# An attention plus routed feed-forward layer: maxima split on GpSimd, PSUM read in output order, all tiles normalised on VectorE, routing over 128 partitions, choosing in fewer steps

**Trace summary.** The page is one execution under the profiler, slowest core; times in us unless marked ns, Lnnn a source line. Parts: engine busy times, 40 slices in busy tenths (PEclk is TensorE's granted clock), DMA queues, the critical chain, the costliest instruction groups (busy, mean ns, idle before and its releaser), DMA issues.

```text
span 230.8 us, 3576 instructions; the slowest of 8 cores (227.0 to 230.8 us)
## 1 busy us (share of the span) xinstructions
PE 198.0 (86%) x1161; PEld 98.1 (43%) x1165; DVE 159.2 (69%) x459; ACT 134.0 (58%) x285; POOL 76.2 (33%) x120
## 2 busy tenths in 40 slices
PE   6576997888899999899998999899888898998940
PEld 6122662333232333233433332322335677887830
DVE  3036598886978696887868885016698359587994
ACT  0242321536477677777788678799119987575321
POOL 1042190332908113025440245317645311113142
PEclk9778899999999999999999999999999999999996
DMA  5924196220652752010011100321200000001012
GB/s 75 228 73 142 45 241 152 60 77 1 183 139 74 251 229 46 13 47 4 0 33 27 48 0 3 53 67 30 46 1 1 0 3 0 23 3 47 0 45 68
DMA packets 14604, 14.88 MB, mean 64 GB/s; under 512 B 4903, under 2 KB 12423, under 8 KB 14327
## 3 DMA queue, kind: packets, MB, share of 16 engines
q1 hardware_dynamic: 12929, 12.68, 20.3%
q0 software_dynamic: 736, 1.41, 2.5%
q10 hardware_dynamic: 921, 0.57, 1.2%
HBM read 5.80 MB, written 1.15 MB: 30 GB/s over the span
## 4 chain that ended last, share of the span: by engine, by line
PE 44%; DVE 24%; ACT 14%; DMA 5%; issue 4%; SPq 3%; POOL 3%; ACTq 0%; POOLq 0%; DVEq 0%
PE ps_o L845 13%; DVE shown L667 13%; PE ps_m L812 8%; PE ps_s L866 8%; ACT probs L630 5%; PE ps_h L1410 4%; DMA x_t<-x_t_d 4%; PE ps_o L761 3%; SPq L358 2%; PE ps_t L1447 2%; PE ps_y L1447 2%; ACT x_t L1114 2%; ACT mixa L1124 1%; ACT hid L1146 1%; DVE hm L1290 1%
## 5 line engine op out<-in xcount | busy, mean ns | idle before, releaser
L630 ACT ACTIVATE probs<-ps_s 128x512 f32<-128x512 f32 (+3 forms) x171 | 77.1, 511 | 28.7 <-PE ps_s L866 27.5
L667 DVE CUSTOM_DVE_ANT_0 shown<-ps_m,causal 128x640 bf16<-128x640 f32 (+3 forms) x96 | 80.7, 886 | 18.7 <-PE ps_m L812 18.5
L812 PE MATMUL ps_m<-ks,qs 96*128 96x512 bf16 (+3 forms) x192 | 45.8, 326 | 7.7 <-DVE mx L667 5.2
L866 PE MATMUL ps_s<-qs,ks 99*128 99x512 bf16 (+3 forms) x171 | 47.3, 331 | 0.9 <-ACT probs L630 0.7
L554 POOL TENSOR_SCALAR_AFFINE_SELECT probs<-probs 128x512 f32<-128x512 f32 x32 | 20.4, 637 | 75.0 <-ACT probs L630 75.0
L845 PE MATMUL ps_o<-probs,vq 128*32 128x512 f32 (+3 forms) x384 | 40.7, 497 | 2.7 <-ACT probs L630 1.2
L866 PEld LDWEIGHTS ps_s<-qs,ks 99*128 99x128 bf16 x171 | 15.1, 97 | 40.3 <-ACT probs L630 28.7
L812 PEld LDWEIGHTS ps_m<-ks,qs 96*128 96x128 bf16 x192 | 16.4, 98 | 25.2 <-DVE mx L667 14.1
L1410 PE MATMUL ps_h<-xm,ffn_weights 128*128 128x256 f32 (+1 forms) x100 | 21.5, 348 | 1.2 <-ACT hid L1146 0.8
L1410 PEld LDWEIGHTS ps_h<-xm,ffn_weights 128*128 128x128 f32 x100 | 15.7, 190 | 3.9 <-issue 2.0
L1146 ACT ACTIVATE hid<-ps_h,ffn_weights 128x256 f32<-128x256 f32 (+1 forms) x20 | 12.0, 620 | 5.9 <-PE ps_h L1410 5.9
(11 more groups left out here) (117 smaller groups left out, 261.9 us busy)
## 6 DMA issues: line engine op xcount, KB each, us to landing
ffn_weights<-ffn_d SPq DMA_DIRECT2D x1, 1555.0 KB, 10.3
qs<-parts SPq DMA_DIRECT2D x12, 128.0 KB, 2.5
ks<-parts SPq DMA_DIRECT2D x12, 128.0 KB, 2.5
x_t<-x_t_d SPq DMA_DIRECT2D x4, 256.0 KB, 8.6
x_rows<-x_rows_d SPq DMA_DIRECT2D x1, 1024.0 KB, 7.3
qs<-parts SPq DMA_DIRECT2D x14, 64.0 KB, 3.5
ks<-parts SPq DMA_DIRECT2D x14, 64.0 KB, 2.1
heads_in<-o_sb SPq DMA_DIRECT2D x12, 64.0 KB, 2.5
```

What stands on the lines that cost most here:

```text
L630: act.activation(probs[:, (NST * j + st) % PB, h, 0:width], score_bank(n)[:, 0:width], ACT.Exp, scale=SCALE)\
L667: taken = dve.tensor_tensor_reduce(out=shown[:, k % 2, i * CHUNK:i * CHUNK + width], in0=unit[:, i * CHUNK:i * CHUNK + width], in1=causal[ ...
L812: return pe.matmul(out, qs[0:TROWS, c, j * QUAD + h, q], ks[0:TROWS, kc, j * QUAD + h, 0:wide], start=start, stop=stop)
L866: pe.matmul(score_bank(n)[:, 0:width], ks[0:MROWS, kt // CT, j * QUAD + h, kt % CT * P:(kt % CT + 1) * P], qs[0:MROWS, c, j * QUAD + h, of ...
```

**Starting point.**

- median of 3 executions: 232.23 us (232.17 to 234.01)
- the profiled execution: 232.54 us, span of its slowest core 230.8 us
- spans of the 8 cores: 227.0 to 230.8 us
- PE (TensorE matmul) busy: 198.0 us, 86% of the span
- DVE (VectorE) busy: 159.2 us, 69%
- ACT (ScalarE) busy: 134.0 us, 58%
- POOL (GpSimd) busy: 76.2 us, 33%
- chain that ended last: PE 44%, DVE 24%, ACT 14%, DMA 5%

**Reference program.**

```python
q, k, v = split(einsum('bsd,ndh->bnsh', x, W_qkv))
attn = softmax(einsum('bnqh,bnkh->bnqk', q, k) * 0.25 + causal_mask)
out = einsum('bnqk,bnkh->bnqh', attn, v).reshape(B, -1, S)
x = layernorm(x + einsum('bds,nhd->bsd', out, W_out))

x_mixed = mix(x)                  # three-tap mix along the sequence, per column
h = einsum('bspm' <- x_mixed, W1) + b1
stacked = einsum('bspd' <- h, W2) + b2
scores = tanh(x_mixed @ Wo1 + bo1) @ Wo2 + bo2      # 9 scores a token
collapsed = the path of stacked with the highest score (first one on a tie)
x = layernorm(x + layernorm(x + collapsed) * gamma + beta)
```

**Modification.** The split of the maxima takes the same steps on plain instead of negated values (the constant under the keys turns its sign), and seven of the eight splits are issued by GpSimd, at the head of the step in which VectorE takes the last unit. ScalarE reads the hidden units from PSUM with a stride and writes them in the order in which they lie. All eight tiles of the first norm are normalised by VectorE; ScalarE did four of them. The routing matmul takes 128 rows, with ones in the upper half and the bias as row 0 of `wo2`. The choice compares the maximum with PSUM itself, one fused instruction a tile.

```diff
-TWO_ONES = 1.0019378662109375
+TWO_MINUS_ONES = -1.0058441162109375
-DVE_NORMS = 2
+def pool_splits():
+    found = {}
+    for n, rows in enumerate(ROWS_BEFORE):
+        for k in rows:
+            if ROWS[k][0] == "unit" and k == last_unit_index(ROWS[k][1], ROWS[k][3] // CT):
+                found[ROWS[k][1], ROWS[k][3] // CT] = n // QUAD
+    return found
+POOL_SPLITS = pool_splits()
...
+        def split(eng, j, c):
+            t = CHUNKS * j + c
+            most = mx[:, j % 2, c, :, :].rearrange("p n t -> p (n t)")
+            eng.wait_ge(rows_taken, taken_by_vector(last_unit_index(j, c)))
+            if t:
+                eng.wait_ge(max_turned, t)
+            eng.tensor_copy(mparts[:, 0, :], most).then_inc(max_chain, 1)
+            eng.wait_ge(max_chain, 3 * t + 1)
+            eng.tensor_tensor(mrest[:, :], most, mparts[:, 0, :], ALU.subtract).then_inc(max_chain, 1)
+            eng.wait_ge(max_chain, 3 * t + 2)
+            eng.tensor_copy(mparts[:, 1, :], mrest[:, :]).then_inc(max_chain, 1)
+            eng.wait_ge(max_chain, 3 * t + 3)
+            eng.tensor_tensor(mparts[:, 2, :], mrest[:, :], mparts[:, 1, :], ALU.subtract).then_inc(max_split, 1)
...
 # GpSimd, at each step of each quad
                     if j == 0 and st in (3, 5, 7):
                         split_late(EARLY + (3, 5, 7).index(st) + 1)
+                    for jc, step in POOL_SPLITS.items():
+                        if step == NST * j + st:
+                            split(pool, *jc)
...
 # VectorE
-                if k == last_unit_index(j, c):
-                    split(j, c)
+                if k == last_unit_index(j, c) and (j, c) not in POOL_SPLITS:
+                    split(dve, j, c)
...
 # GpSimd, the first norm: every group goes the way of the first two
+            pool.memset(th[0:DM, :, :], 1.0).then_inc(ones_made, 1)
-                if g < DVE_NORMS:
-                    pool.tensor_tensor(rs_a[:, tiles], ve_a[:, tiles], half[:, tiles], ALU.pow).then_inc(rs_a_done, 1)
-                    return
-                pool.wait_ge(nm_a_done, g - DVE_NORMS + 1)
-                rsqrt(rs_a[:, tiles], ve_a[:, tiles], nm_a[:, tiles], nb_a[:, tiles], rs_a_done, g, norm_done)
+                pool.tensor_tensor(rs_a[:, tiles], ve_a[:, tiles], half[:, tiles], ALU.pow).then_inc(rs_a_done, 1)
...
 # ScalarE, keep_hidden; its normalize(2) and normalize(3) are gone
-                        return tile.rearrange("p (t h l) -> p t l h", h=HD, l=LANES)
-                    bank = ps_h[:, n % 2, 0:width].rearrange("p (t l h) -> p t l h", l=LANES, h=HD)
+                        return tile.rearrange("p (t h l) -> p t h l", h=HD, l=LANES)
+                    bank = ps_h[:, n % 2, 0:width].rearrange("p (t l h) -> p t h l", l=LANES, h=HD)
...
 # VectorE, choose
-                link(dve.tensor_tensor(sums, made, bo2.broadcast_to(shape), ALU.add))
-                link(dve.tensor_reduce(best[:, 0, 0:nt], sums, AX_X, ALU.max))
-                link(dve.tensor_tensor(same, sums, each(0), ALU.is_equal))
-                link(dve.tensor_tensor(sums, same, prio.broadcast_to(shape), ALU.mult))
-                link(dve.tensor_reduce(best[:, 1, 0:nt], sums, AX_X, ALU.max))
-                dve.tensor_tensor(pick(c), sums, each(1), ALU.is_equal).then_inc(picked, 1)
+                link(dve.tensor_reduce(best[:, 0, 0:nt], made, AX_X, ALU.max))
+                for t in range(nt):
+                    ins = dve.scalar_tensor_tensor(out=sc[:, t, :], in0=ps_c[:, t * PATHS:(t + 1) * PATHS],
+                                                   scalar=best[:, 0, t:t + 1], in1=prio, op0=ALU.is_equal, op1=ALU.mult)
+                link(ins)
+                link(dve.tensor_reduce(best[:, 1, 0:nt], ranks, AX_X, ALU.max))
+                dve.tensor_tensor(pick(c), ranks, each(1), ALU.is_equal).then_inc(picked, 1)
...
 # VectorE, the order of the feed-forward part
             mix(0)
             first_norm(2)
             mix(1)
+            normalize(2)
             first_norm(3)
             choose(0)
+            normalize(3)
             mix(2)
...
 # TensorE, route
-                    last = pe.matmul(ps_c[...], th[DM:P, c % 2, t * P:(t + 1) * P], wo2[DM:P, :], ...)
+                    last = pe.matmul(ps_c[...], th[:, c % 2, t * P:(t + 1) * P], wo2[:, :], ...)
```

More of the change, by code:

```diff
@@ L99 @@
 _at = 0
-for _name, _width in (("w1", KC * MC * P), ("w2", MC * D), ("bias", MC), ("wo2", PATHS), ("gb", 2 * D), ("bo2", PATHS),
+for _name, _width in (("w1", KC * MC * P), ("w2", MC * D), ("bias", MC), ("wo2", PATHS), ("gb", 2 * D),
                       ("mixk", 3 * KC), ("prio", PATHS)):
@@ L172, with last_unit_index @@
 ROWS_BEFORE = rows_before_scores()
+def last_unit_index(j, c):
+    return max(i for i, r in enumerate(ROWS) if r[0] == "unit" and r[1] == j and r[3] // CT == c)
+def pool_splits():
[6 more added lines that the diff above has]
+POOL_SPLITS = pool_splits()
 WIDE_FROM = BANKS * -(-(1 + max(n for n, rows in enumerate(ROWS_BEFORE) if rows)) // BANKS)
@@ L181, in taken_by_vector @@
     return sum(r[0] != "qk" for r in ROWS[:k + 1])
-def last_unit_index(j, c):
-    return max(i for i, r in enumerate(ROWS) if r[0] == "unit" and r[1] == j and r[3] // CT == c)
 def layer(nc, x_t_d, x_rows_d, wqk_d, wv_d, wout_d, ffn_d, const_d, key_ones_d, out_d):
@@ L671, in take @@
                 taken.then_inc(rows_taken, 1)
[L673 to L687, removed]
             def keep_turned(k):
@@ L917, in feed_forward @@
     gb = ffn[:, FIELDS["gb"]].rearrange("p (g d) -> p g d", g=2)
-    bo2 = ffn[:, FIELDS["bo2"]].rearrange("p (o q) -> p o q", o=1)
     mixk = ffn[:, FIELDS["mixk"]].rearrange("p (w k) -> p w k", w=3)
-    prio = ffn[:, FIELDS["prio"]].rearrange("p (o q) -> p o q", o=1)
+    prio = ffn[:, FIELDS["prio"]]
     with ExitStack() as ctx:
@@ L938, in feed_forward @@
         sc = sb("sc", [P, FT, PATHS])
-        eq = sb("eq", [P, FT, PATHS])
         best = sb("best", [P, 2, FT])
@@ L948, in feed_forward @@
         rs_a = sb("rs_a", [P, TILES])
-        nb_a = sb("nb_a", [P, TILES])
         st_b = sb("st_b", [P, FT, 6])
@@ L954, in feed_forward @@
         ve_a = sb("ve_a", [P, TILES])
-        nm_a = sb("nm_a", [P, TILES])
         ve_b = sb("ve_b", [P, FT])
@@ L972, in feed_forward @@
         last_inverted = sem("last_inverted")
-        nm_a_done = sem("nm_a_done")
         centred = sem("centred")
@@ L979, in feed_forward @@
         rs_c_done = sem("rs_c_done")
-        norm_done = sem("norm_done")
         x1_done = sem("x1_done")
@@ L1100, in scalar @@
             act.wait_ge(ffn_loaded, 16)
[L1102 to L1109, removed]
             def keep_transposed(g):
@@ L1169, in scalar @@
             keep_hidden(0, (0, 1))
-            normalize(2)
             keep_hidden(0, (2, 3, 4))
@@ L1176, in scalar @@
             keep_hidden(1, (1,))
-            normalize(3)
             keep_hidden(1, (2, 3, 4))
@@ L1232, in first_norm @@
                 dve.tensor_scalar(ve_a[:, t0:t1], mv_a[:, t0:t1, 1], EPS, None, ALU.add).then_inc(ve_a_done, 1)
-                if g >= DVE_NORMS:
-                    dve.tensor_scalar(nm_a[:, t0:t1], mv_a[:, t0:t1, 0], -1.0, None, ALU.mult).then_inc(nm_a_done, 1)
             def normalize(g):
@@ L1268, in choose @@
                 made = ps_c[:, 0:nt * PATHS].rearrange("p (t q) -> p t q", q=PATHS)
-                sums, same = sc[:, 0:nt, :], eq[:, 0:nt, :]
-                link(dve.tensor_tensor(sums, made, bo2.broadcast_to(shape), ALU.add))
-                link(dve.tensor_reduce(best[:, 0, 0:nt], sums, AX_X, ALU.max))
-                link(dve.tensor_tensor(same, sums, each(0), ALU.is_equal))
-                link(dve.tensor_tensor(sums, same, prio.broadcast_to(shape), ALU.mult))
-                link(dve.tensor_reduce(best[:, 1, 0:nt], sums, AX_X, ALU.max))
-                dve.tensor_tensor(pick(c), sums, each(1), ALU.is_equal).then_inc(picked, 1)
+                ranks = sc[:, 0:nt, :]
+                link(dve.tensor_reduce(best[:, 0, 0:nt], made, AX_X, ALU.max))
[5 more added lines that the diff above has]
+                dve.tensor_tensor(pick(c), ranks, each(1), ALU.is_equal).then_inc(picked, 1)
             def mask_hidden(c):
@@ L1415, in route @@
                 pe.wait_ge(th_kept, c + 1)
+                if c == 0:
+                    pe.wait_ge(ones_made, 3)
                 if c:
@@ L1418, in route @@
                 for t in range(FCH[c][1]):
-                    last = pe.matmul(ps_c[:, t * PATHS:(t + 1) * PATHS], th[DM:P, c % 2, t * P:(t + 1) * P], wo2[DM:P, :],
+                    last = pe.matmul(ps_c[:, t * PATHS:(t + 1) * PATHS], th[:, c % 2, t * P:(t + 1) * P], wo2[:, :],
                                      start=True, stop=True)
@@ L1534 @@
         "bias": bias.reshape(MC, P).T,
-        "wo2": np.concatenate([spare(DM, PATHS), np.asarray(L0_ffn_Wo2)]),
+        "wo2": np.concatenate([np.asarray(L0_ffn_bo2)[None], spare(DM - 1, PATHS), np.asarray(L0_ffn_Wo2)]),
```

(3 more changed lines are left out.)

**Predicted.** TensorE was taken to set attention's pace, and a nearly full ScalarE the feed-forward head until TensorE binds. Sum: 232.2 - 1.5 (splits) - 2.3 (head) - 0.4 (last choice) = 228.0 us, range 225.5 to 231.0.

**After the run.** Change in run time: -1.5%.

The changed kernel takes 229.31 us (median of 4, 228.65 to 229.98) against 232.63 us for the kernel before, a ratio of 0.985 with a 95% interval of 0.982 to 0.988: 3.3 us less. In the profiled execution the slowest core's span is 228.2 us (230.8 before).

A forecast was written before the change was run, and what follows sets the result against it.

The forecast's parts named there:

- Splits moved to GpSimd: Attention: seven splits leave VectorE, each taken to delay TensorE about 0.2 us, 1.5 us gained in all.
- The feared way to slower: Attention: GpSimd's splits end late, TensorE stands about 1 us at each of seven; 236.5 us, chance 0.07 for slower.
- A hidden unit of 256 columns at about 400 ns: Feed-forward head, ScalarE: 716 ns falls to about 400; six such reads and six half-width ones give back about 3.2 us.
- 2.3 us at the head of the feed-forward part: 171 to 191 us: ScalarE sheds 5 us of work, but TensorE's idle time caps the gain near 2.3 us.
- Nothing from 191 to 210 us: Feed-forward after the head: TensorE is already full there, so nothing comes back.
- 1.8 us of ScalarE's normalisations taken off the chain: Feed-forward head: four normalisations of 0.58 us leave ScalarE, of which the chain holds 1.8 us.
- 0.4 us at the end from the shorter choice: VectorE's closing chain: the last choice loses two steps of 0.18 us plus a gap, 0.4 us gained.
- Routing over 128 rows is free: Routing matmul: going to 128 rows was claimed to cost nothing.

**Why the prediction was right in direction and close in size.**

The main cause of the 3.3 us: half is ScalarE's reads of the hidden units from PSUM in output order, half the splits of the maxima that VectorE no longer does. With the old strided writes put back alone, the feed-forward part took 58.0 to 58.1 us again on the cores whose clock held (58.1 before the change, 56.5 after). The new reads alone in the old kernel took it to 56.8. With the splits put back on VectorE alone, attention took 135.8 to 136.2 us (136.1 to 136.4 before, 134.3 to 134.9 after). The prediction was 228.0 us, within 225.5 to 231.0; 229.3 was measured. Of the 1.3 us between them 0.4 us is the kernel before, which took 232.6 us in this comparison and not 232.2; the gain was 3.3 us where 4.2 was forecast.

- **Splits moved to GpSimd, predicted 1.5 us in all.** Measured about 1.6 us of attention, of which the run with the splits back returned 1.4. The price of 0.2 us for each of seven was right on average only, and by luck: one gave nothing that shows, five gave 0.15 to 0.3 us, and one gave 0.5 us, the one whose first step on VectorE had taken 1.1 us beside a GpSimd instruction. The feared way to slower, GpSimd's splits coming late for TensorE's transposes, did not occur: GpSimd's four steps of 196 to 218 ns ended 0.8 to 3.5 us ahead of the transpose that reads them, and TensorE's waits for VectorE at the matmuls that make the score tiles for the maxima fell from 5.2 us in 12 stands to 3.2 us in 7.
- **A hidden unit of 256 columns at about 400 ns, read from the evidence of another strided PSUM read.** It took 470 ns (716 before). The evidence held for its own row: the output's 512 columns are read from PSUM with a stride in 592 ns, and a copy of 512 columns without one takes 592 too. But a plain copy of 256 columns takes 384 ns, so the hidden unit's is 86 ns longer for a reason that was not tried; it also adds a bias. So six wide and six half-wide units gave ScalarE 2.2 us, not the 3.2 us forecast (246 and 114 ns each).
- **2.3 us at the head of the feed-forward part, capped by TensorE's idle time.** This is the step that failed. From the first variance to the first routing matmul of chunk 2, at 191 us of the kernel before, 1.1 us was gained (21.6 to 20.5 us), and TensorE still stood idle 2.7 of the 20 us from 171 to 191. With the choice of chunk 0 moved ahead of the added normalisation, and nothing else, the head fell by a further 1.2 us, to 19.3: the 2.3 us that the prediction had asked for. The whole part then took 55.3 us. The prediction saw that the choice would wait behind one more normalisation, and priced it too low. ScalarE stood 1.05 us for it, then spread the marks and copied two tiles before the tanh on which TensorE's next matmul in order waited. So the late choice bound the head, and not TensorE's own work.
- **Nothing from 191 to 210 us, since TensorE is already full there.** This failed too, and made up for part of the step before. TensorE was busy 18.57 of 18.60 us, yet the stretch shrank from 18.6 to 18.1 us. With the strided writes back it took 18.6 us again, and with the new reads as the only change 18.4. A matmul's end is modelled in the profile, so a full row does not show that TensorE works at its peak. Which part gave the other 0.3 us was not traced.
- **1.8 us of ScalarE's normalisations taken off the chain.** They gave nothing. With them back on ScalarE alone, and the new reads kept, the feed-forward part took 56.1 us, 0.4 less than with them on VectorE. Once the reads were short ScalarE had room, and VectorE's order was what counted. With the old writes kept and the normalisations moved, the stretch was 58.0 to 58.1 us, no better than before the change.
- **0.4 us at the end from the shorter choice.** The choice of chunk 4 did shrink from 1.16 to 0.81 us on the closing chain. An idle 0.27 us of VectorE at the second norm of chunk 3, absent before, gave most of it back, so 0.1 us net. It was there in the two experiments that leave VectorE's instructions as they are or only reorder them (strided writes back, choice of chunk 0 first), and absent in the three that change their number (splits on VectorE, normalisations on ScalarE, six steps). Its cause stays open. The shorter choice mattered more at chunk 0, where six small steps, put back alone, took 0.7 us longer than the four and the clock fell behind them: the whole feed-forward part took 58.8 us.
- **Routing over 128 rows is free.** The matmuls took 257 ns (260 before) and their weight loads 190 (186). It was not run by itself.
- **Not foreseen: the clock.** The longer stand of TensorE, 1.4 us where it was 0.7, came before a fall of the granted clock on one of eight cores in the profiled execution, and that core lost 1.7 us, its whole feed-forward gain. The other seven stood as long and kept their clock, and the core was not the slowest, so the measured time has nothing of it. With the choice put back to six steps the stand was 2.1 us, all eight cores fell to the lower level, at a cost of some 1.6 us beside the longer choice, by my estimate. With the choice of chunk 0 moved ahead, the longest stand for a tanh was 0.2 us, and no core fell.

The page "GPSIMD Engine Reference" of the Trainium skill, section "Key points", says that GpSimd shares its SBUF interfaces with VectorE and that they contend when VectorE's instruction is in a two-port mode or has two SBUF inputs. The trace agrees that GpSimd can hold VectorE up, in one case: a cast of 16 columns took 1.12 us beside a GpSimd instruction of 1.16 us and 0.17 us in other splits. No row shows the mode in which the cast ran, and the next step, a subtraction with two SBUF inputs, kept its 0.17 us beside a GpSimd cast of 0.65 us.

The page "TensorE: Matmul & The Clock Gate" of the Trainium skill, section "What's actually happening", names a level of 1.2 GHz for an idle TensorE and 2.4 GHz for a busy one. The trace agrees on the levels: a granted clock of 0.50 between 179 and 181 us in the kernel with six steps, and 1.00 from 183 us on.

**What to carry to other kernels.**

Before work is moved from a full engine to one with idle time, look where in the receiving engine's order it lands: a short chain that another engine waits for, here a choice of 0.8 us, belongs ahead of it. The busy shares said that VectorE had 6.6 us to spare in 20; the place cost 1.2 us. Nor does a full row say that nothing can be gained: TensorE's, at 18.57 of 18.60 us busy, got 0.5 us shorter. Where a tile must be reordered, compare a strided read from PSUM with a strided write to SBUF by rows of the same kernel: a third of the instruction's time lay there.

**What the runs showed of the hardware that was not expected.**

- For 512 columns a strided PSUM read cost ScalarE nothing that shows, 592 ns against 592 for a plain copy, while a write with a stride of eight float32 made a hidden unit of 256 columns take 716 in place of 470 ns. The page "SBUF — State Buffer" of the Trainium skill, section "Door 1: The DMA port swizzle", says that SBUF works in lines of 16 bytes and that an access which crosses to a new line pays. The trace agrees in direction: 246 ns more for 256 columns. A second row does too: the copy of a transposed tile, 256 columns written with a stride of 16 float32, took 612 to 618 ns in both kernels, a plain copy 384.
- After stands of TensorE of 1.3 to 1.5 us in the feed-forward part the granted clock fell on one core of eight (kernel after), one of eight (splits on VectorE) and three of eight (strided writes); after one of 2.1 us (six steps) on eight of eight; where no stand was longer than 0.8 us on none, in four kernels. A fall after the shorter stands cost its core 1.4 to 1.7 us. The length of the stand alone does not decide: 1.3 us came before three falls, 1.4 us before one.
- An idle 0.25 to 0.27 us of VectorE stood before the same instruction on every core of three kernels: the kernel after, the one with the choice first, and the one with strided writes. On no core of the other five did it stand. Its cause stays open.
